# Expert rows weighted on chip and added by the scatter DMA into two sums per token, with a closing pass over pairs of tiles

**Trace summary.** The page is one execution under the profiler, slowest core; times in us unless marked ns, Lnnn a source line. Parts: engine busy times, 40 slices in busy tenths (PEclk is TensorE's granted clock), DMA queues, the critical chain, the costliest instruction groups (busy, mean ns, idle before and its releaser), DMA issues. The chain is left out here.

```text
span 944.0 us, 15302 instructions
## 1 busy us (share of the span) xinstructions
PE 767.5 (81%) x3592; PEld 585.0 (62%) x3594; DVE 616.6 (65%) x1042; ACT 359.2 (38%) x561; POOL 396.7 (42%) x450
## 2 busy tenths in 40 slices
PE   3899999998966898787999969999999899991000
PEld 1678888787742343654887857877887787880000
DVE  4746552278686337978666757677767577654996
ACT  3432322211443421004565645665565555640000
POOL 1000000027643054412566645666667566652664
PEclk9899999999995999798999979999999999996555
DMA  9604000130106000000455766656666566425783
GB/s 347 235 1 145 1 1 1 48 154 32 58 1 222 1 0 1 1 23 23 160 193 200 268 219 219 216 182 223 223 216 236 176 220 220 164 87 213 286 283 119
DMA packets 41372, 132.59 MB, mean 140 GB/s; under 512 B 6329, under 2 KB 6457, under 8 KB 38784
## 3 DMA queue, kind: packets, MB, share of 16 engines
q1 hardware_dynamic: 28464, 94.21, 27.2%
q0 software_dynamic: 12880, 38.03, 12.6%
HBM read 106.78 MB, written 29.62 MB: 144 GB/s over the span
## 5 line engine op out<-in xcount | busy, mean ns | idle before, releaser
L756 PE MATMUL ps<-hi_ring,xgT_hi 128*128 x320 | 134.4, 420 | 10.9 <-DVE w_big L1404 8.3
L758 PE MATMUL ps<-hi_ring,xgT_lo 128*128 x320 | 127.1, 397 | 0.0
L757 PE MATMUL ps<-w_big,xgT_hi 128*128 x320 | 126.5, 395 | 0.0
L468 POOL DMA_INDIRECT work<-h_rows,stage x81 | 97.1, 1199 | 64.5 <-POOL stage L466 55.0
L1404 DVE TENSOR_TENSOR w_big<-w_big,hi_ring (+1 forms) x64 | 112.6, 1764 | 6.5 <-issue 6.5
L494 POOL DMA_INDIRECT expert_rows<-work,stage x80 | 83.5, 1044 | 76.0 <-POOL stage L492 64.8
L421 POOL TENSOR_TENSOR xs<-xs,scratch 128x512 f32<-128x512 f32 x12 | 15.7, 1312 | 214.2 <-DVEq L1264 214.2
L675 ACT ACTIVATE hi_ring<-w_big (+1 forms) x64 | 94.7, 1484 | 16.8 <-issue 8.6
L756 PEld LDWEIGHTS ps<-hi_ring,xgT_hi 128*128 128x128 f32 x320 | 61.2, 191 | 22.4 <-issue 12.3
L758 PEld LDWEIGHTS ps<-hi_ring,xgT_lo 128*128 128x128 f32 x320 | 61.0, 191 | 13.6
L1397 DVE TENSOR_TENSOR xgT_lo<-ps,xgT_hi 128x512 fp32r<-128x512 f32 x81 | 56.0, 691 | 18.4 <-ACT xgT_hi L671 13.9
(11 more groups left out here) (224 smaller groups left out, 1646.7 us busy)
## 6 DMA issues: line engine op xcount, KB each, us to landing
w_big<-in_gate_dram SPq DMA_DIRECT2D x32, 512.0 KB, 3.6
w_big<-in_up_dram SPq DMA_DIRECT2D x32, 512.0 KB, 4.8
w_big<-in_down_dram SPq DMA_DIRECT2D x32, 512.0 KB, 6.2
w_qh<-expert_rows SPq DMA_DIRECT2D x16, 1024.0 KB, 4.9
xs<-in_x_dram SPq DMA_DIRECT2D x4, 1024.0 KB, 9.8
h_rows<-work SPq DMA_DIRECT2D x4, 1024.0 KB, 4.3
out_dram<-xs SPq DMA_DIRECT2D x16, 256.0 KB, 2.2
w_qh<-in_wmod_dram SPq DMA_DIRECT2D x3, 1024.0 KB, 19.9
```

The lines of the kernel that those rows point to most:

```text
L468: pool.indirect_dma_start(out=xg[:, par, :], out_offset=None, in_=h2_dram, in_offset=bass.IndirectOffsetOnAxis(ap=stage[:, par, 0:1], axis ...
L756: pe.matmul(out, hi, w_hi, start=first, stop=False)
L757: pe.matmul(out, hi, w_lo, start=False, stop=False)
L758: return pe.matmul(out, lo, w_hi, start=False, stop=last)
```

**Timings so far.**

| what | us |
|---|---|
| time, median of 3 runs (lowest to highest) | 948.28 (945.8 to 950.66) |
| the profiled execution's own time | 945.81 |
| its span | 944.0 |
| busy: PE / VectorE / GpSimd / ScalarE | 767.5 / 616.6 / 396.7 / 359.2 |
| weights of the choices on VectorE (lines 1367 to 1374), start of first to start of last | 417.27 to 424.17 |
| stretch 600 to 700: PE / VectorE / GpSimd / ScalarE busy | 97.45 / 70.49 / 63.79 / 57.67 |
| the same stretch: DMA engines' busy share, rate | 0.63, 219 GB/s |
| stretch 860 to 944: PE / VectorE / GpSimd / ScalarE busy | 0.00 / 65.92 / 44.45 / 0.00 |
| the same stretch: DMA engines' busy share, rate | 0.68, 249 GB/s |

**Task.**

```python
scores = jnp.sqrt(jax.nn.softplus(flat @ router_w.T))          # [2048, 32]
_, idx = jax.lax.top_k(scores + expert_bias, 4)
topv = jnp.take_along_axis(scores, idx, axis=1)
topv = topv / (topv.sum(axis=-1, keepdims=True) + 1e-20)
probs = zeros([2048, 32]).at[rows, idx].set(topv)
for wg, wu, wd, p in experts:                                   # 32 of them
    out = out + p[:, None] * (silu(clip(flat @ wg.T)) * clip(flat @ wu.T) @ wd.T)
out = out + clamped_swiglu(flat, shared_gate_w, shared_up_w, shared_down_w)
x = x + gb * out
```

**Change tried.**

`expert_rows` is replaced by two DRAM tensors of one row per token (and 128 rows for empty slots), one for tiles of even number and one for odd. The scatter DMA adds its rows to what is there (`compute_op=ALU.add`). The rows are weighted before that: ScalarE multiplies by the weight of each row as it copies out of PSUM. The normalised probabilities of a token are stored as 32 more columns of its row in `h2_rows`, come with the gather, and VectorE picks the expert's column (`take_p`). The index columns for the gather and the scatter are copied by VectorE and ScalarE in place of GpSimd. The shared expert's rows, unscaled, are stored as the starting value of the first sum; the second is zeroed by a DMA early in the kernel. The closing pass reads two sums in place of four rows, and works on two tiles at a time, on VectorE alone. The computation of four weights per token (`weights`) becomes one over all experts (`probs`), placed before `places`.

```diff
-NONE = TOK * K
+WX = D + NE
...
-        h2_dram = nc.dram_tensor("h2_rows", [TOK, D], F32).ap()
-        y_dram = nc.dram_tensor("expert_rows", [TOK * K, D], F32).ap()
+        h2_dram = nc.dram_tensor("h2_rows", [TOK, WX], F32).ap()
+        acc_dram = [nc.dram_tensor(f"expert_sums{n}", [TOK + P, D], F32).ap() for n in range(2)]
...
-        pk = sb("pk", [P, K, NT])
...
+        pcol = sb("pcol", [P, 4])
...
+        sums = [w[:, at:at + NT * D].rearrange("p (t n) -> p t n", t=NT) for w, at in ((w_qh, 4 * C * D), (w_big, 0))]
...
+            sp.wait_ge(zeros_ready, 1)
+            sp.dma_start(acc_dram[1].rearrange("(t p) d -> p t d", p=P),
+                         zeros.rearrange("p (t n) -> p t n", t=1).to_broadcast([P, NT + 1, D])).then_inc(zeros_stored, 16)
...
+            sp.dma_start(acc_dram[0][TOK:TOK + P, :], xs[:, 0, :]).then_inc(sums_begun[0], 16)
...
+            acc_v = [a[0:TOK, :].rearrange("(t p) d -> p t d", p=P) for a in acc_dram]
+            for t in range(NT):
+                if t == GT:
+                    sp.wait_ge(probs_ready, 1)
+                    sp.dma_start(h2_dram[:, D:WX].rearrange("(t p) e -> p t e", p=P), rt[:, 5]).then_inc(probs_stored, 16)
+                sp.wait_ge(sy_read, t + 1)
+                sp.dma_start(acc_v[0][:, t, :], srow[:, t % 2, :]).then_inc(sums_begun[t % 2], 16)
...
-
-            def load_y(i, j):
-                sp.dma_start(qh[:, j, :], y_v[:, bass.ds(i, 1), :].rearrange("p t n -> p (t n)")).then_inc(y_loaded[j], 16)
-
-            for j in range(4):
-                load_y(j, j)
-
-            def store_out(i, j, refill):
-                sp.wait_ge(out_ready, i + 1)
-                sp.dma_start(out_v[:, bass.ds(i, 1), :], xs[:, bass.ds(i, 1), :]).then_inc(out_stored, 16)
-                if refill:
-                    load_y(i + 4, j)
-
-            with sp.Fori(0, NT // 4 - 1) as n:
-                for j in range(4):
-                    store_out(n * 4 + j, j, True)
-            for j in range(4):
-                store_out(NT - 4 + j, j, False)
-            sp.wait_ge(out_stored, 16 * NT)
+            for n in range(NT // 2):
+                for a in range(2):
+                    sp.dma_start(sums[a][:, 2 * n:2 * n + 2, :], acc_v[a][:, 2 * n:2 * n + 2, :]).then_inc(y_loaded[n], 16)
+            for n in range(NT // 2):
+                sp.wait_ge(out_ready, n + 1)
+                sp.dma_start(out_v[:, 2 * n:2 * n + 2, :], xs[:, 2 * n:2 * n + 2, :]).then_inc(out_stored, 16)
+            sp.wait_ge(out_stored, 8 * NT)
...
+            pool.wait_ge(mod_col_done, 1)
+            pool.memset(zeros, 0.0).then_inc(zeros_ready, 1)
...
-            def add_shared(g):
-
-                for t in range(GT * g, GT * (g + 1)):
-                    pool.wait_ge(sy_read, t + 1)
-                    link(pool.tensor_tensor(srow[:, t % 2, :], srow[:, t % 2, :], modrow[:, t // (T // P), ROWS.index(GB), :], ALU.mult))
-                    pool.tensor_tensor(xs[:, t, :], xs[:, t, :], srow[:, t % 2, :], ALU.add).then_inc(sy_added, 1)
...
-            def fetch(u, par, nth, first=False):
-
-                if not first:
-                    pool.wait_ge(xt_done, u - 1)
-                pool.tensor_copy(stage[:, par, 0:1], tab[:, bass.ds(u, 1), 0]).then_inc(staged, 1)
-                wait_alone(staged, nth + 1)
+            def fetch(u, par):
+
+                wait_alone(staged_in, u + 1)
                 pool.indirect_dma_start(out=xg[:, par, :], out_offset=None, in_=h2_dram,
                                         in_offset=bass.IndirectOffsetOnAxis(ap=stage[:, par, 0:1], axis=0))\
                     .then_inc(gathered[par], 16)
...
-                    pool.wait_ge(tab_ready, 1)
+                    pool.wait_ge(probs_stored, 16)
                     for u in range(2):
-                        fetch(u, u, u, first=True)
+                        fetch(u, u)
...
-            def send(u, i, par, nth, first=False):
-
-                pool.wait_ge(y_ready, u + 1)
-                if not first:
-                    pool.wait_ge(stored[par], i * 16)
-                pool.tensor_copy(stage[:, par, 1:2], tab[:, bass.ds(u, 1), 1]).then_inc(staged, 1)
-                wait_alone(staged, nth + 1)
-                pool.indirect_dma_start(out=y_dram, out_offset=bass.IndirectOffsetOnAxis(ap=stage[:, par, 1:2], axis=0),
-                                        in_=ye[:, par, :], in_offset=None, bounds_check=NONE - 1, oob_is_err=False)\
+            def send(u, par):
+
+                wait_alone(y_ready, u + 1)
+                pool.indirect_dma_start(out=acc_dram[par], out_offset=bass.IndirectOffsetOnAxis(ap=stage[:, par, 1:2], axis=0),
+                                        in_=ye[:, par, :], in_offset=None, compute_op=ALU.add)\
                     .then_inc(stored[par], 16)
 
...
-            for u in range(2, 4):
-                fetch(u, u % 2, u)
-            fetch(4, 0, 4)
-            send(0, 0, 0, 5, first=True)
-            fetch(5, 1, 6)
-            send(1, 0, 1, 7, first=True)
+            for u in range(2, 5):
+                fetch(u, u % 2)
+            pool.wait_ge(sums_begun[0], 16 * (NT // 2 + 1))
+            pool.wait_ge(sums_begun[1], 16 * (NT // 2))
+            send(0, 0)
+            fetch(5, 1)
+            pool.wait_ge(zeros_stored, 16)
+            send(1, 1)
             with pool.Fori(3, pairs) as i:
-                fetch(i * 2, 0, i * 4 - 4)
-                send(i * 2 - 4, i - 2, 0, i * 4 - 3)
-                fetch(i * 2 + 1, 1, i * 4 - 2)
-                send(i * 2 - 3, i - 2, 1, i * 4 - 1)
-            fetch(pairs * 2, 0, pairs * 4 - 4)
+                for par in range(2):
+                    fetch(i * 2 + par, par)
+                    send(i * 2 - 4 + par, par)
+            fetch(pairs * 2, 0)
             for n in range(4):
-                send(pairs * 2 - 4 + n, pairs - 2 + n // 2, n % 2, pairs * 4 - 3 + n)
+                send(pairs * 2 - 4 + n, n % 2)
             for par in range(2):
                 pool.wait_ge(stored[par], pairs * 16)
             pool.sem_inc(all_stored, 1)
-
...
-            with pool.Fori(0, NG) as g:
-                for j in range(GT):
-                    i = g * GT + j
-                    wait_alone(sum_ready, i + 1)
-                    y0 = qh[:, j, 0:D]
-                    pool.tensor_tensor(y0, y0, modrow[:, bass.ds(g // GPB, 1), ROWS.index(GB), :].rearrange("p o n -> p (o n)"), ALU.mult)\
-                        .then_inc(pool_step, 1)
-                    pool.wait_ge(pool_step, i + count[0] + 1)
-                    xi = xs[:, bass.ds(i, 1), :].rearrange("p o n -> p (o n)")
-                    pool.tensor_tensor(xi, xi, y0, ALU.add).then_inc(out_ready, 1)
...
-                        sc.wait_ge(sy_added, t - 1)
+                        sc.wait_ge(sums_begun[t % 2], 16 * (t // 2 + (t % 2 == 0)))
...
-            def evac_y(t, i, par, first=False):
+            def evac_y(t, i, at, par, first=False):
                 sc.wait_ge(y_done, t + 1)
                 if not first:
                     sc.wait_ge(stored[par], i * 16)
-                sc.activation(ye[:, par, :], ps[:, 6 + par, :], ACT.Copy).then_inc(y_ready, 1)
+                sc.activation(stage[:, par, 1:2], tab[:, bass.ds(t, 1), 1], ACT.Copy)
+                sc.activation(ye[:, par, :], ps[:, 6 + par, :], ACT.Identity, scale=pcol[:, bass.ds(at, 1)]).then_inc(y_ready, 1)
...
+                ve.wait_ge(zeros_stored, 16)
...
-            def shared_add(g):
+            def shared_rows(g):
 
                 for t in range(GT * g, GT * (g + 1)):
                     ve.wait_ge(sy_done, t + 1)
+                    ve.wait_ge(sums_begun[t % 2], 16 * (t // 2 + (t % 2 == 0)))
                     ve.wait_ge(sy_read, t)
-                    link(ve.tensor_tensor(tr[:, t % 2, :], ps[:, 6 + t % 2, :], modrow[:, t // (T // P), ROWS.index(GB), :], ALU.mult))
-                    ve.sem_inc(sy_read, 1)
-                    ve.tensor_tensor(xs[:, t, :], xs[:, t, :], tr[:, t % 2, :], ALU.add)
+                    ve.tensor_copy(srow[:, t % 2, :], ps[:, 6 + t % 2, :]).then_inc(sy_read, 1)
+
+            def probs():
+
+                ve.wait_ge(sel_ready, NG)
+                link(ve.tensor_tensor(rt[:, 5], sel_bf, rt[:, 0], ALU.mult))
+                link(ve.tensor_reduce(psl[:, :], rt[:, 5], AX.X, ALU.add))
+                link(ve.tensor_scalar(psl[:, :], psl[:, :], P_EPS, None, ALU.add))
+                link(ve.reciprocal(psl[:, :], psl[:, :]))
+                ve.tensor_tensor(rt[:, 5], rt[:, 5], psl[:, :].rearrange("p (t e) -> p t e", e=1).to_broadcast([P, NT, NE]),
+                                 ALU.mult).then_inc(probs_ready, 1)
...
-                link(ve.tensor_scalar(tab[:, :, 1], ps[:, 4, 0:TABW], -1.0, float(NONE), ALU.mult, ALU.add))
-                link(ve.tensor_single_scalar(tab[:, :, 0], tab[:, :, 1], K.bit_length() - 1, ALU.arith_shift_right))
```

(121 more changed lines are left out.)

2 lines of the change are left out of this document (removed).

**Forecast.** TensorE bounds the expert tiles, VectorE the closing pass. Closing gains 43 us, the earlier weights work 2 net, less 1 to 2 for the expert tiles and extra stores: 905 us, between 892 and 925.

**Outcome.** Change in run time: -2.8%.

| | before | after |
|---|---|---|
| median, us (lowest to highest) | 948.11 (945.8 to 950.66, 4 runs) | 921.57 (917.57 to 926.74, 4 runs) |
| ratio to before, 95% interval | | 0.9723 (0.9667 to 0.9778) |
| span of the profiled execution, us | 944.0 | 915.8 |
| first scatter issued at | 451.9 | 442.7 |
| last scatter issued at | 856.7 | 873.2 |

The kernel is 26.5 us faster. The two profiled spans differ by 28.2 us, and the marks in the table split that without a rest: 9.2 us earlier into the loop, 44.7 us less after it, and 25.7 us more within it. So the close gave all that was hoped for, and the loop took more than half of it back.

A forecast was written before the change was run, and what follows sets the result against it.

The forecast's parts named there:

- the loop: Expert tiles, first to last scatter: TensorE the limit, ScalarE and VectorE have room; 1 to 2 us allowed with extra stores.
- the close: From the last scatter to the end: three VectorE operations over two tiles, 43 to 45 us in place of 87.
- The start: Ahead of the first expert tile: old weights computation leaves, new probabilities cost some earlier; net gain 2 us.
- the weights block: Old weights computation, 7 us of VectorE ahead of the first expert tile, leaving a stretch where TensorE waits.
- the new probabilities: Computation over all experts, placed earlier in the kernel; claimed to cost about 2.5 us.
- its own landing: Scatter's 3.3 us landing in the expert tiles; twice or nearly three times stays hidden, buffer wanted 10 us later.
- under 0.8: DMA engines' share during the expert tiles: doubling the scatter's half would raise it from 0.63 to under this.
- The way to the other side: Adding at DRAM over four times slow, 80 tiles wait about 1 us each: about 983 us; chance of slower 0.09.

**Why the prediction was right in direction and size of the close, and wrong in the loop.**

The prediction said 905 us, between 892 and 925; the kernel takes 921.57, down from 948.11.

**The close, right.** Predicted: three operations on two tiles, 1.2 us each, 30 us for eight pairs, 43 to 45 us in all in place of 87. Measured: 1.22 us, 29.3 us, 42.6 us in place of 87.3. The shorter closing pass is the main cause of the measured gain: 44.7 us. It was readable from before: a pass bound by VectorE at about 4.6 us a tile, and a row of the same engine that gave the price of a column.

One half of the reason was not in the prediction, which laid the gain to fewer and wider operations alone. The 4.6 us a tile held only beside GpSimd. In the trace before, each of the 18 fused operations that overlap no GpSimd operation took 0.75 us, and each of the 30 that overlap one took 1.52 to 1.61; the first tile, without GpSimd, took 3.12 us and a later one about 4.63. VectorE's stretch of the pass shrank from 72.9 to 29.3 us, and by these durations some 23 of the 43.6 us come from GpSimd having nothing left to do there, the rest from fewer and wider operations. This split is an estimate from one trace; no run took GpSimd's two operations out alone. The price came out right because the prediction took the old pace as measured and the changed pass leaves GpSimd idle.

**The start, right in kind, too small.** Predicted: 2 us from the weights block less the new probabilities. Measured: the first expert clip 7.9 us and the first scatter 9.2 us earlier. With the old block of four weights put back the kernel took 924.0 us, 2.4 more, close to the predicted term, which was meant after the cost of the new probabilities; no run separates that cost. What was missed is that the change also takes the addition of the shared rows from GpSimd, and with it a slowdown of VectorE's table building: eight instructions took 9.05 us beside GpSimd's additions and 2.0 us without. The Trainium skill, page "SBUF — State Buffer", section "SBUF: two separate sides", says that GpSimd and some operations of VectorE (those in a two-port mode, or with two inputs in SBUF) share a pair of ports, which one of them holds for its whole instruction while the other waits. The traces agree with that: of those eight instructions the seven that run beside GpSimd's operations from their start took 1.27 to 1.42 us each, the one that slipped in between 0.32, as all do where GpSimd is idle. No run here added the GpSimd work back by itself, so this part is argued from two traces.

**The loop, the step that failed.** Predicted: "ScalarE and VectorE gain small ones and have room", and 1 to 2 us for the loop. Measured: 25.7 us, 404.8 to 430.5. It was judged by shares: VectorE 70% busy, DMA engines 63%. Two things were wrong with that.

- VectorE's instructions of a tile form a chain with ScalarE and TensorE, and in a tile with a weight split it is nearly as long as the tile: in a tile of 5.27 us VectorE waited 0.48 us. The change put about 0.8 us in front of the clip, 0.6 of it a register load that counts as no busy time at all. With the load taken away the kernel took 912.5 us.
- The adding scatter was taken as one cost, its own landing, which must come within two tiles. That held: it landed in 5.8 us and ScalarE waited 1.6 us for it in all. But it raised the DMA engines' share from 0.63 to 0.86, above the "under 0.8" predicted: the sum allowed 14.4 points for a doubled scatter, and the adding alone took 21.5. The others paid: down weights landed in 8.7 us in place of 6.2, and ScalarE waited 20.8 us for weights in place of 8.2. With the adding alone taken out the kernel took 913.9 us.

Each repair alone gave 9.1 and 7.6 us; both together gave 35.8 (885.7 us) and a loop of 400.4 us, shorter than before the change. That shows both that these two account for the loop's loss and that neither shows its full weight by itself. With the register load gone, the adding kept and a third of the weight bytes left out, the kernel took 890.7 us: the adding scatter acts mainly through the weights it delays, though this run cannot tell their lateness from their volume. The Trainium skill, page "DMA: Bandwidth & Descriptors", section "Rules for kernel authors", says that an accumulating DMA reads its destination and writes it later. The trace fits a transfer that costs more than its bytes: GpSimd's queue moved 19.89 MB in 52.8% of the engines' time when adding and 19.93 MB in 31.3% when overwriting. The read itself shows in no byte count of the two traces (99.72 MB read from HBM in both).

**The way to the other side** was put at an adding scatter over four times as slow, with waits on buffers or weights of 1 us a tile. The kind of wait on weights was right and came at a far lower price: the landing grew by a factor of 1.8, and the loss from both ceilings was 0.33 us a tile.

**The sum.** Predicted 43 + 2 - 1 to 2; measured by the traces 44.7 + 9.2 - 25.7 = 28.2 in span, 26.5 in median time. That the time lies inside the range is partly luck: the unforeseen 7.2 us at the start hide as much of the loop's loss, and without them the kernel would, by this sum, have taken about 929 us, outside it.

**What to carry to other kernels.**

A loop that runs near the pace of one engine has to be read as a chain per iteration, with the register loads and waits that count as no busy time; a busy share of 70% is no proof of room. When a DMA is made dearer, look at who shares the engines and how much lead those transfers have, not only at its own deadline. When undoing one part gives little, undo two together before the parts are called innocent: two ceilings of like height hide each other. And a mean of instruction times can be a mixture of two speeds: sort the instructions by what runs beside them before pricing work that is taken off a neighbouring engine.

**What the runs showed of the hardware that was not expected.**

- The scatter of 128 rows of 2 KB held GpSimd at least 986 ns before and 972 ns in the changed kernel with overwriting, 1552 ns when adding (medians 1017, 1582 and 2183, so part of the longer hold is not the adding's). It landed in 3.3, 3.4 and 5.8 us in the stretch 600 to 800. Adding left 5120 more packets in the whole execution (55115 against 49995), 64 for each of 80 scatters.
- Loading an expert's number from SBUF into a VectorE register ahead of a copy that uses it left the engine idle 0.6 us (34.3 us over 58 times in 440 to 850), and this shows only as "issue" ahead of the copy.
- Small VectorE instructions of 128x98 took 9.05 us for eight beside GpSimd's additions, 2.01 us alone. A fused multiply-add of 128x512 on VectorE took 1.52 us or more beside a GpSimd operation, 0.75 alone.
- Moving one 0.15 us copy of gather indices behind the clip, with the pick that it belongs to, made the kernel 36 us slower: GpSimd, which issues gathers and scatters in one order, waited 82.1 us for that copy in place of 17.7, and TensorE 49.7 us for gathered rows in place of 3.6.
